# Attention kernel on one core: the instruction orders of the four compute engines laid anew

## What was changed

The strings of PE, ACT, DVE and POOL are replaced, with the indices at which some letters begin. Every string has the same letters as often as before, so each engine does the same work. In the tensor engine's string the 16 row-maxima tiles of a pair stood in ten unbroken runs (2, 2, 1, 2, 2, 1, 2, 1, 2, 1); in the new string they stand in nine (2, 1, 2, 1, 2, 1, 3, 2, 2).

```diff
-PE_ORDER = '11Vq222qVV11q2V2xV12VV22V11Vv11VV222v12V11zVVt12y11Vt2y122qV'
-PE_FIRST = {'1': 11, 'V': -11, 'q': 5, '2': 0, 'x': 0, 'v': 2, 'z': 0, 't': -2, 'y': -2}
-ACT_ORDER = 'HqHEEqEHqHHExEHHEEEHHnvHEEvEHHEtHEHtHEHEqE'
-ACT_FIRST = {'H': -2, 'q': 5, 'E': 0, 'x': 0, 'n': 0, 'v': 2, 't': -2}
-DVE_ORDER = 'RNqRRNqNNqGRqNRNsNRGNxNRRRRNvNGNRvNRzRRNyRRNyGN'
-DVE_FIRST = {'R': 10, 'N': -1, 'q': 4, 'G': -3, 's': 0, 'x': 0, 'v': 2, 'z': 0, 'y': -2}
-POOL_ORDER = 'LLLLLLLLLaLLLLLLL'
+PE_ORDER = '11qV221Vq22q2VV11VV1x222vV11VVV22v221tV111zVVyV112t2y211qVV2'
+PE_FIRST = {'1': 10, 'q': 5, 'V': -10, '2': 0, 'x': 0, 'v': 2, 't': -2, 'z': 0, 'y': -2}
+ACT_ORDER = 'EqHEEqHHqEEHEHxHEEHEHvHEvEEEtHHHnHtEEHEqHH'
+ACT_FIRST = {'E': -1, 'q': 5, 'H': -1, 'x': 0, 'v': 2, 't': -2, 'n': 0}
+DVE_ORDER = 'qNRRNqNRqGNNqNRRRxNGNsNRRvNGNNvNRRzRRyRNRNGyNRR'
+DVE_FIRST = {'q': 4, 'N': -1, 'R': 10, 'G': -3, 'x': 0, 's': 0, 'v': 2, 'z': 0, 'y': -2}
+POOL_ORDER = 'LLLLLLLLLLLLLLLLa'
 POOL_FIRST = {'L': 0, 'a': 0}
```

## The computation

```python
# x: (4, 1024, 128); 16 heads of 64, so 8 pairs of heads a batch, 32 pairs in all
x = x + layernorm(attention(layernorm(x)))      # softmax(q k^T * scale + rel_bias) v, then Wo, bo
x = x + layernorm(ffn(layernorm(x)))            # a 128 x 128 linear map by FFT, then bias
```

## Baseline

| | |
|---|---|
| time, median of 3 (lowest, highest) | 1299.96 us (1299.94, 1300.81) |
| the profiled execution: its time, its span | 1301.06 us, 1299.3 us |
| PE busy | 1252.2 us (96%) |
| ACT busy | 1184.5 us (91%) |
| POOL busy | 1143.0 us (88%) |
| DVE busy | 1132.5 us (87%) |
| granted TensorE clock, mean | 0.989 of full speed |

### One profiled run, no edit

The page is one execution under the profiler, slowest core; times in us unless marked ns, Lnnn a source line. Parts: engine busy times, 40 slices in busy tenths (PEclk is TensorE's granted clock), DMA queues, the critical chain, the costliest instruction groups (busy, mean ns, idle before and its releaser), DMA issues.

```text
span 1299.3 us, 42229 instructions
## 1 busy us (share of the span) xinstructions
PE 1252.2 (96%) x17430; PEld 809.7 (62%) x17430; DVE 1132.5 (87%) x2871; ACT 1184.5 (91%) x1473; POOL 1143.0 (88%) x687
## 2 busy tenths in 40 slices
PE   4799999999999999999999999999999999999996
PEld 2256666666666666666666666666666666666665
DVE  6888989889888889888889998888988988988865
ACT  6699999999999999988999999999899999998895
POOL 8499899998988999988899899998899889988893
PEclk8799999999999999999999999999999999999998
DMA  6742223332232433222333323333222343322201
GB/s 179 194 112 67 73 61 91 96 98 70 69 84 70 112 97 87 76 69 62 96 97 97 100 73 71 82 97 96 72 70 68 84 128 97 95 65 73 60 19 34
DMA packets 80033, 111.74 MB, mean 86 GB/s; under 512 B 21248, under 2 KB 43776, under 8 KB 79840
## 3 DMA queue, kind: packets, MB, share of 16 engines
q1 hardware_dynamic: 79360, 108.45, 32.1%
q10 hardware_dynamic: 480, 0.59, 0.2%
HBM read 53.06 MB, written 3.24 MB: 43 GB/s over the span
## 4 chain that ended last, share of the span: by engine, by line
PE 67%; POOL 14%; ACT 8%; issue 5%; DVE 3%; SPq 1%; DMA 1%; DVEq 0%; ACTq 0%; POOLq 0%
PE st L872 16%; POOL PP L1044 13%; PE pre L872 8%; PE pv L887 8%; PE pv L889 7%; PE pv L888 7%; PE st L854 5%; PE aux L905 5%; PE aux L935 4%; ACT P L966 3%; ACT PP L983 3%; PE pre L854 3%; PE aux L926 2%; PE aux L916 1%; ACT ys L1017 1%
## 5 line engine op out<-in xcount | busy, mean ns | idle before, releaser
L1044 POOL TENSOR_TENSOR PP<-P,PP 128x1024 f16<-128x1024 f32 x504 | 1060.8, 2137 | 121.7 <-ACT PP L983 118.9
L983 ACT ACTIVATE PP<-P 128x1024 f16<-128x1024 f32 x504 | 516.8, 1054 | 1.0
L1090 DVE CUSTOM_DVE_ANT_0 st<-st,toep 128x1024 f32<-128x1024 f32 x342 | 422.1, 1248 | 9.2 <-issue 7.5
L887 PEld LDWEIGHTS pv<-V,PP 128*128 128x128 f16 x4032 | 372.1, 99 | 85.2 <-issue 59.3
L887 PE MATMUL pv<-V,PP 128*128 128x65 f16 x4032 | 410.9, 193 | 1.3 <-POOL PP L1044 1.3
L888 PE MATMUL pv<-V,PP 128*128 128x64 f16 x4032 | 409.7, 193 | 0.0
L889 PE MATMUL pv<-V,PP 128*128 128x65 f16 x4032 | 408.6, 195 | 0.0
L888 PEld LDWEIGHTS pv<-V,PP 128*128 128x128 f16 x4032 | 373.8, 97 | 24.6
L889 PEld LDWEIGHTS pv<-V,PP 128*128 128x128 f16 x4032 | 374.1, 97 | 0.0
L966 ACT ACTIVATE P<-st 128x1024 f32<-128x1024 f32 x336 | 340.8, 1023 | 25.1 <-DVE st L1102 20.5
L872 PE MATMUL st<-q,k 128*128 128x512 f16 x1364 | 341.6, 381 | 5.1 <-ACT P L966 4.0
(11 more groups left out here) (186 smaller groups left out, 1331.8 us busy)
## 6 DMA issues: line engine op xcount, KB each, us to landing
toep<-brow_d SPq DMA_DIRECT2D x64, 480.0 KB, 4.5
q<-hiT SPq DMA_DIRECT2D x128, 128.0 KB, 2.3
k<-hiT SPq DMA_DIRECT2D x126, 128.0 KB, 2.3
near<-erow_d SPq DMA_DIRECT2D x64, 154.0 KB, 3.0
q<-loT SPq DMA_DIRECT2D x64, 128.0 KB, 2.3
k<-loT SPq DMA_DIRECT2D x64, 128.0 KB, 2.3
k<-far_d SPq DMA_DIRECT2D x62, 64.0 KB, 2.0
ys<-L_attn_x SPq DMA_DIRECT2D x7, 512.0 KB, 5.0
```

What stands on the lines that cost most here:

```text
L887: nc.tensor.matmul(acc, PP[:, u % 2, j, 0, part], v[:, DH:2 * DH + 1], start=(j == 0), stop=False)
L983: nc.scalar.activation(PP[:, u % 2, j, 0, :], P32[:, a % RING, :], ACT.Copy).then_inc(ph_done, 1)
L1044: nc.gpsimd.tensor_tensor(PP[:, u % 2, j, 1, :], P32[:, a % RING, :], PP[:, u % 2, j, 0, :], ALU.subtract).then_inc(lo_done, 1)
L1090: nc.vector.tensor_tensor_reduce(out=banks[:, :], in0=banks[:, :], in1=toep[:, u % 3, 128 * tile:128 * tile + N], scale=-1.0, scalar=3.0e3 ...
```

## On the chip

New time over old: 1.0087, so slower.

| | before | after |
|---|---|---|
| time, median (lowest to highest) | 1300.07 us (1299.27 to 1301.24), 6 runs | 1312.29 us (1309.29 to 1313.0), 6 runs |
| ratio to before, 95% interval | | 1.0087 (1.0077 to 1.0098) |
| the profiled execution: its time, its span | 1301.06 us, 1299.3 us | 1312.33 us, 1310.5 us |
| PE, DVE, ACT, POOL busy | 1252.2, 1132.5, 1184.5, 1143.0 us | 1257.1, 1120.6, 1176.1, 1142.1 us |

The new order is slower by 12.2 us. (PE is the tensor engine, DVE the vector engine, ACT the scalar engine, POOL GpSimd.) The next row answers to the earlier trace rows: from 200 to 600 us of the changed kernel, with the same columns.

What follows compares the result with a forecast made beforehand. The prediction took the tensor engine to bound the whole middle of the kernel: 1300 - 7 (shorter stream) + 2 (new waits) = 1295 us, range 1288 to 1303.

Steps and rivals of the forecast that it cites:

- the tensor engine bounds the kernel, so that a new order gains only by a shorter stream and loses by its waits: Whole middle of the kernel: tensor engine busy 398.51 of 400 us, so only a shorter stream gains, less any waits.
- one group of row-maxima tiles fewer saves 0.23 us in each of 31 pairs, 7 us: Tensor engine's string: ten groups a pair become nine, one group worth 0.20 to 0.27 us, about 7 us over 31 pairs.
- 0.06 us of new waits a pair, 2 us in all, is enough to allow: Allowance for new waits under the new order: 0.06 us a pair, 2 us added to the time.
- these bunches make the tensor engine wait 0.5 us in each pair: Strongest way to slower: 31 x 0.5 = 15 us of waits against 7 gained, 1308 us; chance of slower 0.21.
- the 0.21 that it gave to slower: Chance of a slower kernel; faster by over 0.2% got 0.61, within 0.2% got 0.18.
- POOL runs dry and ACT may wait for it: ACT's new order: four exponentials before the next rounding copy, at most three before; the ring holds four; no separate size given.
- six row-maxima tiles without a pass-2 tile between might stall: Tensor engine's new order: six row-maxima tiles with no pass-2 tile between; no separate size given.

## Looking back

### Why the prediction was wrong

The main cause: the new order fills the ring of four 32-bit tiles, in which ACT's exponentials wait for ACT's rounded copy and then for POOL's subtraction, and this closes a loop through POOL. In a pair where POOL has both a residual addition and a norm's steps, the loop is longer than the tensor engine's own pair, 38.8 against 38.1 us. ACT lays four exponentials with no copy between, the fourth waits until POOL has emptied a place, and POOL then idles until the next copy, 2.63 us in the pair looked at. With POOL's subtraction cut to three quarters, and no order touched, the changed kernel took 1301.3 us instead of 1312.29: 11.0 of the 12.2 us. With only twelve additions of 1.27 us on POOL cut to a fifth of that, 6.6 us went, for some 12 us less work on an engine that has 1142 us of it: seven of them stand with a norm's steps right ahead of the pairs that waited, and an eighth ahead of the pair with the long stall.

Of the 11.0 us, the waits of 0.5 to 0.7 us in seven pairs are 4.7. The profiles show the rest as one long stall for the row maxima (3.6 us in its pair) and as 2.7 us in the second pair of the start. With POOL's subtraction cut neither was there; why the long stall went isn't shown, and waits of up to 1.1 us for the maxima stayed. Nor is all of this the new order's own: the old order, with POOL's subtraction cut and the wait for the maxima taken away, gained 3.5 us as well, 1.5 of them in that second pair.

The second cause is a shorter lead for the row maxima, which go by DMA from DVE to the first pass-2 tile of their head. Without that dependence the kernel took 1307.26 us, 5.0 less, and with both changes 1296.03, where the old order with both took 1296.37. So the two together cover the 12.2 us.

The busy share of PE showed little of this. The waits below are therefore taken from the start times of the matmuls, each gap between two tiles against the shortest usual one between tiles of those kinds.

- **That the tensor engine bounds the kernel, so that a new order gains only by a shorter stream and loses by its waits:** right as a frame. It rested on 398.51 us busy of 400 and 3.9 us of waits in 1000. These undercount: by the start times the order before waited 8.4 us from the second pair on. The changed kernel too shows 397.65 of 400 us and is 0.9% slower. The Trainium skill, Perfetto Trace Analysis, Identifying the Most-Contended Engine, says that the busy share of matmuls is not a good measure of how close a kernel is to the roofline, since matmuls are pipelined; the trace agrees, as the share fell by 0.2% where the time grew by 0.9%.
- **That one group of row-maxima tiles fewer saves 0.23 us in each of 31 pairs, 7 us:** right in kind, slightly large. By the start times entering a group costs about 0.095 us (0.128 us from a value tile's last matmul to the group, against 0.034 to another value tile) and leaving it about 0.09 us (0.308 against 0.223 between two row-maxima tiles), and the whole stream became 5.6 us shorter. The Trainium skill, TensorEngine Tiling (Array Packing), Key Properties, says that changing the tiling mode drains TensorE; the trace agrees so far that both costs stand at the edges of these groups, whose matmuls alone use 64 rows of the array.
- **That 0.06 us of new waits a pair, 2 us in all, is enough to allow:** this is the step that failed. The waits and the slower matmuls around them were 16.8 us more in the changed kernel than in the one before, 0.5 us a pair. In the prediction's own words for the other side, "these bunches make the tensor engine wait 0.5 us in each pair", at 1308 us, the size was there, under the 0.21 that it gave to slower.
- **That POOL runs dry and ACT may wait for it:** the mechanism was right and was left without a price. The trace before the change had what was needed (the chain of waits there: start us, us, what):

```profile
651.30 1.23 POOL ys L1055
...
653.75 0.20 POOL lst L1072
653.95 14.65 POOL PP L1044 x7
```

The next fence has an exponential (L966), a 't' (L1004) and a copy (L983) of ACT's timeline in that trace.

```profile
653.21 1.02 ACT L966 ACTIVATE P<-st 128x1024 f32<-128x1024 f32 x1 [0.49 <-DVE st L1102]
...
655.20 0.60 ACT L1004 ACTIVATE OT<-aux 128x512 f32<-128x512 f32 x1
655.69 1.05 ACT L983 ACTIVATE PP<-P 128x1024 f16<-128x1024 f32 x1
```

A pair has 16 of POOL's subtractions, 14.65 / 7 = 2.09 us apart; an addition with a norm's steps takes 653.95 - 651.30 = 2.65 us; and from the fourth exponential to the end of the next copy stand those three operations on ACT's new string, 1.02 + 0.60 + 1.05 = 2.7 us. Summed around the loop they give 38.8 us, over the 38.0 us that a pair without such work on POOL took there.

- **That six row-maxima tiles without a pass-2 tile between might stall:** they do, but the wait seen is that of the third of the six, which needs the PSUM buffer that the fourth exponential reads. With one swap in ACT's string, which puts a copy of 1.06 us ahead of that exponential so that only three are ahead, the kernel took 1327.63 us, 15.3 us more.
- **What was not in it:** the way of the maxima. From the second pair on, the old order left 9.3 to 9.4 us from the last row-maxima tile of a pair's second head to that head's first pass-2 tile, the new one 7.2 to 8.1 in all pairs but the one with the long stall. In the new order the way takes some 6.1 us when it is clear (1.95 to the end of DVE's row maxima, 2.3 for the transpose, 1.8 for the store), but the transpose is issued up to 1.6 us late where SyncE is at other transfers, and once took 4.4 us. In the old order DVE was done later, after some 3.1 us, so the room to spare shrank less than the lead: from about 2.1 us to between 1.1 and 1.6. A transpose of 4.2 us came in the old order too and fitted in. In the new order PE waited there in 12 pairs, once for 2.1 us; in the old order never.

The shorter stream was real but was not cashed in. With POOL's work cut and the maxima's wait taken away in both, the new order took 1296.03 us and the old one 1296.37. The other waits, for exponentials in steps of 0.19 us, for DVE's row maxima and ahead of the output products, are 6 us more in the new order and eat the 5.6 us. Which of the four strings would have to move to end them wasn't tried.

### What to carry to other kernels

In a kernel that repeats one order on several nearly full engines, go round every closed loop before you count a saving on the busiest one: the operations between the point where a ring is full and the point where its reader gets the next piece, plus the reader's whole work for the period with its occasional jobs. If that sum is above the period, each round with such a job pays the difference, as here 0.7 us; and cutting a ring's slack to zero once in a period costs its reader a stretch of idle time, here 2.63 us. Compare start times of an engine's instructions between the two traces, not its busy share, which showed little of 12 us here.

### What the runs showed of the hardware

A stall of TensorE can cost more than its own length: behind 2.1 us in which it waited, the granted clock read 0.52 and 0.63 in the next two stretches of 2 us, that is, mostly at the lower of its two levels (1.2 GHz), and the pair took 3.6 us longer than with POOL's subtraction cut, where that stall didn't come. In that run a stall of 1.1 us stood in another pair: the clock read 1.00 behind it, and the pair took 1.0 us longer than its neighbours. Behind the waits of 0.7 us the matmuls inside tiles lost no more than 0.3 us in a pair.
